# Earlier loads of B, a reordered gate and a two-plane bias product in a fused adaptive-convolution, expert and quantized layer

### What does this kernel compute?

```python
# first block
att  = softmax(MLP(cond))                     # 8 mixing weights per batch entry
aggw = einsum('bk,koi->boi', att, weight)     # one 64x64 matrix per batch entry
agg_b = att @ bias_k
h0   = einsum('boi,bih->boh', aggw, x) + agg_b[:, :, None]
scores = h0 @ Wr.T                            # 64 experts, the best 16 kept
G    = scatter(softmax(top16(scores)))
h    = einsum('nd,krd->nkr', h0, A)           # A: 64 experts of rank 16
x    = x + 2.0 * einsum('nkr,kdr->nd', h * G[:, :, None], B)
# second block
z    = grouped_conv(x, conv_weight, 9 taps) + (cond @ c_weight.T)[:, :, None] + fside[None, :, None]
x    = x + (z @ (qw * sw).T + bias)           # qw: int32
```

### What does the change do?

Three new buffers lie in memory that is idle early: two in the place of `taps`, one in that of `x1_ph`. Pieces 0 to 2 of B go there and are issued ahead of the last four pieces of A; pieces 3 to 6 follow in the `raw` buffers, piece 7 where piece 0 was. Tiles of x are issued each behind the wait that frees its part of `xb`; the taps, the bias and the context come after them. ScalarE's and VectorE's lists are reordered: the exponent and tile 0's second `p_lo` come before most of B's splitting. The `agg_b` product, one fp32 matmul, becomes two fp32r ones over a split of `bias_terms`. Eight filler matmuls become six.

```diff
-            sp.dma_start(taps_raw[:, :, :, :].rearrange("p q g n -> p (q g n)"), conv_taps).then_inc(taps_in, 16)
-            sp.dma_start(sw_bc[:, :], sw.broadcast_to([P, 1])).then_inc(bias_in, 16)
-            sp.dma_start(bias_bc[:, :], bias.broadcast_to([P, NO])).then_inc(bias_in, 16)
+            for n in range(3):
+                load("b", n)
             sp.wait_ge(ctx_sb, 1)
             sp.dma_start(ctx_rows, ctx_own[:, :]).then_inc(ctx_out, 16)
             for n in range(4, JC):
                 load("an", n)
             sp.wait_ge(ctx_out, 16)
+            for n in range(3, 7):
+                load("b", n)
+            sp.wait_ge(sc_t_ps, 1)
+            sp.dma_start(xb[:, 0, :], x[0, :, :]).then_inc(x_in[0], 16)
+            sp.wait_ge(rsw_sb, 1)
+            sp.wait_ge(agg_b_ps, 1)
+            sp.dma_start(xb[:, 1, :], x[1, :, :]).then_inc(x_in[1], 16)
+            sp.wait_ge(sc_ps, 1)
+            sp.wait_ge(agg_lo_sb, T)
+            sp.dma_start(xb[:, 2, :], x[2, :, :]).then_inc(x_in[2], 16)
+            load("b", 7)
+            sp.wait_ge(gates_sb, 1 + P // KX)
+            sp.dma_start(xb[:, 3, :], x[3, :, :]).then_inc(x_in[3], 16)
+            sp.dma_start(taps_raw[:, :, :, :].rearrange("p q g n -> p (q g n)"), conv_taps).then_inc(taps_in, 16)
+            sp.dma_start(sw_bc[:, :], sw.broadcast_to([P, 1])).then_inc(bias_in, 16)
+            sp.dma_start(bias_bc[:, :], bias.broadcast_to([P, NO])).then_inc(bias_in, 16)
             sp.dma_start(ctx_bc[:, :], ctx_rows.rearrange("(one b) o -> one (b o)", one=1)
                          .broadcast_to([P, NB * C])).then_inc(ctx_in, 16)
-            for n in range(4):
-                load("b", n)
-            sp.wait_ge(g_t_ps, 1)
-            for t in range(T):
-                sp.dma_start(xb[:, t, :], x[t, :, :]).then_inc(x_in[t], 16)
-                load("b", JC // 2 + t)
...
                 if n == 0:
                     act.wait_ge(a1_lo_sb, LC)
-                    act.wait_ge(rs_sb, JC)
+                elif n <= 4:
+                    act.wait_ge(rs_sb, n)
...
             xa_lead(7)
+            act.wait_ge(consts, 2)
+            act.activation(ones_r[:, :], ones[:, :], ACT.Copy).then_inc(ones_r_sb, 1)
+            act.wait_ge(bias_terms_sb, 1)
+            act.activation(bias_hi[:, :, :], bias_terms[:, :, :], ACT.Copy).then_inc(bias_hi_sb, 1)
...
             for t in range(T):
                 p_lead(0, t)
-            for n in range(4, JC):
-                row_sum(n)
+            b_lead(0)
+            row_sum(4)
+            row_sum(5)
             p_lead(1, 0)
-            b_lead(0)
-            b_lead(1)
+            row_sum(6)
             act.wait_ge(gate_step, 2)
             act.activation(s_exp, s_exp, ACT.Exp).then_inc(gate_exp, 1)
+            row_sum(7)
+            b_lead(1)
             b_lead(2)
             p_lead(1, 1)
             b_lead(3)
+            b_lead(4)
+            b_lead(5)
             p_lead(1, 2)
             act.wait_ge(g_t_ps, 1)
             act.activation(g_t[:, :], ps[:, G_T, :], ACT.Copy).then_inc(g_t_sb, 1)
+            b_lead(6)
             hg_lead(0, 0)
             hg_lead(0, 1)
-            b_lead(4)
             p_lead(1, 3)
-            b_lead(5)
-            b_lead(6)
             b_lead(7)
...
             p_rest(0, 3)
+            b_rest(0)
...
             last.then_inc(gate_step, 1)
+            p_rest(1, 0)
             dve.wait_ge(gate_step, 4)
...
-            p_rest(1, 0)
-            b_rest(0)
             b_rest(1)
             p_rest(1, 1)
...
             gated_sum(0)
             b_rest(2)
+            b_rest(3)
             p_rest(1, 2)
             dve.wait_ge(g_t_sb, 1)
             gated(0)
             hg_rest(0)
-            b_rest(3)
+            b_rest(4)
             p_rest(1, 3)
-            b_rest(4)
             b_rest(5)
...
-            keep_clock(8)
+            keep_clock(6)
...
-            pe.wait_ge(bias_terms_sb, 1)
-            pe.matmul(ps[:, AGG_B, :], ones[:, :], bias_terms[:, :, :].rearrange("p t n -> p (t n)"),
-                      start=True, stop=True).then_inc(agg_b_ps, 1)
+            pe.wait_ge(ones_r_sb, 1)
+            pe.wait_ge(bias_hi_sb, 1)
+            pe.matmul(ps[:, AGG_B, :], ones_r[:, :], bias_hi[:, :, :].rearrange("p t n -> p (t n)"), start=True, stop=False)
+            pe.wait_ge(bias_lo_sb, 1)
+            pe.matmul(ps[:, AGG_B, :], ones_r[:, :], bias_lo[:, :, :].rearrange("p t n -> p (t n)"),
+                      start=False, stop=True).then_inc(agg_b_ps, 1)
```

More of the change, by code:

```diff
@@ L95, in adaln_ffn_core @@
         late_end = free[0]
+        stage_at = [free[0]]
         stage = sb("stage", [P, 2, KH, P])
+        stage_end = free[0]
+        slots4_at = [free[0]]
         x1_ph = sb("x1_ph", [P, PH, M])
+        x1_ph_end = free[0]
         b_hi = sb("b_hi", [P, JC, D], f32r)
@@ L104, in adaln_ffn_core @@
         early2_at = [b_lo_end - NLATE * D * 2]
+        slots3_at = [free[0]]
         taps = sb("taps", [P, NQ, NG, 2, P], f32r)
+        taps_end = free[0]
         taps_bf = sb("taps_bf", [P, NQ, NG, P], bf16)
@@ L125, in adaln_ffn_core @@
         slots = (raw + [sb(f"slot{i}", [P, L], f32, slots_at) for i in range(JC - NLATE)]
-                 + [sb(f"slot{i}", [P, L], f32, slots2_at) for i in range(JC - NLATE, JC - NLATE + 2)])
+                 + [sb(f"slot{i}", [P, L], f32, slots2_at) for i in range(JC - NLATE, JC - NLATE + 2)]
+                 + [sb(f"slot{i}", [P, L], f32, slots3_at) for i in range(JC - NLATE + 2, JC - NLATE + 4)]
+                 + [sb(f"slot{JC - NLATE + 4}", [P, L], f32, slots4_at)])
+        assert slots3_at[0] <= taps_end and slots4_at[0] <= x1_ph_end
         assert slots_at[0] <= b_hi_end - NLATE * D * 4 and slots2_at[0] <= b_lo_end - NLATE * D * 2
@@ L137, in adaln_ffn_core @@
         assert late_at[0] <= late_end
+        wr_parts = sb("wr_parts", [P, LC, 2 * KX], f32r, xb_at)
         wr_raw = sb("wr_raw", [P, LC, KX], f32, xb_at)
-        wr_parts = sb("wr_parts", [P, LC, 2 * KX], f32r, xb_at)
-        prod = sb("prod", [P, 2, C, NK], f32, xb_at)
+        bias_terms = sb("bias_terms", [P, T, P], f32, xb_at)
+        bias_lo_at = [xb_at[0]]
+        bias_lo = sb("bias_lo", [P, T, P], f32r, bias_lo_at)
         sc_t = sb("sc_t", [P, ROWS], f32, xb_at)
         agg_w = sb("agg_w", [P, T, P], f32, xb_at)
-        bias_terms = sb("bias_terms", [P, T, P], f32, xb_at)
+        prod = sb("prod", [P, 2, C, NK], f32, xb_at)
         assert xb_at[0] <= xb_end
+        bias_hi = sb("bias_hi", [P, T, P], f32r, stage_at)
+        ones_r = sb("ones_r", [P, P], f32r, stage_at)
+        assert stage_at[0] <= stage_end
         mlp_sb = sb("mlp_sb", [P, NB + 2 * HID + 2 + NK], f32, early_at)
@@ L209, in adaln_ffn_core @@
         agg_bf_sb = sem("agg_bf_sb")
+        ones_r_sb, bias_hi_sb, bias_lo_sb = sem("ones_r_sb"), sem("bias_hi_sb"), sem("bias_lo_sb")
         bias_terms_sb, agg_b_ps, agg_b_sb = sem("bias_terms_sb"), sem("agg_b_ps"), sem("agg_b_sb")
@@ L233, in adaln_ffn_core @@
                  (("an", 4), 0), (("an", 5), 1), (("an", 6), 2), (("an", 7), 3)]
-        LOADS += [(("b", n), n % NRAW) for n in range(JC)] + [(("q", n), n % NRAW) for n in range(LC)]
+        LOADS += [(("b", 0), 11), (("b", 1), 12), (("b", 2), 13), (("b", 3), 0), (("b", 4), 1), (("b", 5), 2),
+                  (("b", 6), 3), (("b", 7), 11)]
+        LOADS += [(("q", n), n % NRAW) for n in range(LC)]
         ORDER = [load for load, _ in LOADS]
@@ L514, in _ @@
             hg_lead(1, 1)
+            act.wait_ge(b_lo_sb, JC)
             act.wait_ge(taps_in, 16)
@@ L707, in _ @@
             mix_terms(1)
+            dve.wait_ge(bias_hi_sb, 1)
+            dve.tensor_tensor(bias_lo[:, :, :], bias_terms[:, :, :], bias_hi[:, :, :].bitcast(f32), ALU.subtract).then_inc(bias_lo_sb, 1)
             a_rest(0)
```

### What did one profiled run look like?

The page is one execution under the profiler, slowest core; times in us unless marked ns, Lnnn a source line. Parts: engine busy times, 40 slices in busy tenths (PEclk is TensorE's granted clock), DMA queues, the critical chain, the costliest instruction groups (busy, mean ns, idle before and its releaser), DMA issues.

```text
span 172.3 us, 2108 instructions; the slowest of 8 cores (167.0 to 172.3 us)
## 1 busy us (share of the span) xinstructions
PE 160.1 (93%) x781; PEld 109.7 (64%) x781; DVE 120.4 (70%) x218; ACT 70.0 (41%) x119; POOL 20.3 (12%) x20
## 2 busy tenths in 40 slices
PE   6999999999996999199997999999999999999992
PEld 2467566777545554187764556558558888898881
DVE  1362999967829938335999769969857888878311
ACT  3875995999473022334097640500500220502000
POOL 1000020000000004000043245405003200000000
PEclk9999999999998799858999999999999999999999
DMA  3999999899870007999608947045043108030221
GB/s 69 310 312 329 303 358 336 282 383 236 279 220 0 0 0 247 328 296 359 234 0 261 297 126 171 4 91 152 0 113 80 55 24 219 0 127 0 83 99 61
DMA packets 16332, 29.48 MB, mean 171 GB/s; under 512 B 1218, under 2 KB 9538, under 8 KB 16322
## 3 DMA queue, kind: packets, MB, share of 16 engines
q1 hardware_dynamic: 16322, 29.35, 55.6%
HBM read 25.15 MB, written 4.20 MB: 170 GB/s over the span
## 4 chain that ended last, share of the span: by engine, by line
PE 77%; DMA 10%; ACT 5%; DVE 5%; issue 1%; DVEq 0%; ACTq 0%
PE ps L836 17%; PE ps L959 17%; DMA raw<-b 10%; PE ps L897 8%; PE ps L892 8%; PE ps L893 8%; PE ps L932 5%; PE ps L831 3%; PE ps L880 3%; PE ps L937 2%; PE ps L869 2%; ACT p_hi L413 1%; ACT b_hi L429 1%; ACT raw L408 1%; PE ps L882 1%
## 5 line engine op out<-in xcount | busy, mean ns | idle before, releaser
L892 PE MATMUL ps<-b_hi,hg_hi 128*128 128x512 f32 x64 | 34.7, 542 | 1.3 <-DVE xb L628 1.2
L836 PE MATMUL ps<-a_hi,x_hi 128*128 128x512 f32 x64 | 29.5, 523 | 0.0
L893 PE MATMUL ps<-b_hi,hg_lo 128*128 128x512 f32 x64 | 25.7, 401 | 0.0
L959 PE MATMUL ps<-q_hi,z_lo 128*128 128x512 f32 x64 | 25.2, 394 | 0.0
L959 PE MATMUL ps<-q_hi,z_hi 128*128 128x512 f32 x64 | 25.0, 391 | 0.0
L897 PE MATMUL ps<-b_lo,hg_bf 128*128 128x512 bf16 x64 | 22.4, 388 | 0.0
L836 PE MATMUL ps<-a_hi,x_lo 128*128 128x512 f32 x64 | 21.8, 402 | 0.0
L836 PE MATMUL ps<-a_lo,hg_bf 128*128 128x512 bf16 x64 | 21.2, 392 | 0.0
L454 ACT ACTIVATE z_hi<-z 128x512 fp32r<-128x512 f32 x8 | 4.6, 624 | 39.7 <-DVE z L652 39.7
L360 POOL CAST hg_bf<-hg_hi 128x512 bf16<-128x512 f32 x8 | 8.5, 1092 | 68.8 <-ACT hg_hi L437 68.8
L880 PE MATMUL ps<-agg_hl,p_hi 128*128 128x256 f32 x32 | 10.5, 430 | 5.7 <-DVE p_lo L576 5.7
(11 more groups left out here) (124 smaller groups left out, 267.9 us busy)
## 6 DMA issues: line engine op xcount, KB each, us to landing
raw<-b SPq DMA_DIRECT2D x8, 512.0 KB, 7.4
raw<-q SPq DMA_DIRECT2D x8, 512.0 KB, 5.1
slot<-xa SPq DMA_DIRECT2D x7, 512.0 KB, 10.0
slot<-an SPq DMA_DIRECT2D x4, 512.0 KB, 16.4
raw<-an SPq DMA_DIRECT2D x4, 512.0 KB, 10.5
xb<-x SPq DMA_DIRECT2D x4, 512.0 KB, 9.0
x_phases<-x_ph SPq DMA_DIRECT2D x4, 512.0 KB, 3.9
runs<-x_phases SPq DMA_DIRECT2D x8, 256.0 KB, 4.1
```

Of the source, the lines that this page charges most:

```text
L836: return pe.matmul(ps[:, bank, :], w[:, c, t * P:(t + 1) * P], v, start=(first and part == 0), stop=(final and part == 2))
L892: pe.matmul(ps[:, X1[h], :], hg_hi[:, c, ts], b_hi[:, c, hs], start=(c == 0), stop=False)
L893: pe.matmul(ps[:, X1[h], :], hg_lo[:, c, ts], b_hi[:, c, hs], start=False, stop=False)
L959: last = pe.matmul(ps[:, Y[h], :], w[:, c, :], q_hi[:, c, hs], start=(c == 0 and part == 0), stop=(c == LC - 1 and part == 1))
```

### How fast was the old version?

| what | value |
|---|---|
| median of 3 runs | 176.68 us (175.81 to 188.46) |
| the profiled execution's own time, and its span | 174.14 us, 172.3 us |
| spans of the eight cores in it | 167.0 to 172.3 us |
| TensorE busy | 160.1 us (93%) |
| VectorE, ScalarE, GpSimd busy | 120.4, 70.0, 20.3 us |
| TensorE idle before `mixed` (L880), released by p_lo | 5.7 us in 2 waits |
| TensorE idle before the projection (L892), released by x1 (L628) | 1.2 us |
| chain that ended last: TensorE, DMA, ScalarE, VectorE | 77%, 10%, 5%, 5% |

### Did it help?

Run time went down by 6.2%.

| what | before | after |
|---|---|---|
| undisturbed executions, us | 175.81, 176.48, 176.68 | 165.31, 165.32 |
| ratio of these, 95% interval | | 0.938 (0.928 to 0.948) |
| the profiled execution's time and span, us | 174.14, 172.3 | 165.32, 163.5 |
| spans of the eight cores in it, us | 167.0 to 172.3 | 160.9 to 163.5 |
| TensorE busy, us | 160.1 (93%) | 155.8 (95%) |

In part of the executions of every kernel here some cores are granted a clock near 0.81 for most of the time and take 12 to 23 us longer; times and spans here are of executions and cores without that, save that cores 0 to 3 of the profile before ran at 0.81 between 38 and 50 us.

What follows compares the result with a forecast made beforehand. TensorE was taken to set the time, busy 160.1 of 172.3 us, with the winnable part between 51 and 92 us. The terms summed to about 8.5 us off an ordinary 176.2, giving 167.7 us, between 164.5 and 171.5.

Steps and rivals of the forecast that it cites:

- the waits at 51 and 68 us: TensorE between 51 and 92 us: it stands still twice for p_lo, 1.60 and 4.14 us; the winnable time lies there.
- the first wait: TensorE waits 1.60 us for p_lo before tile 0's mixing; claimed to go with the low clock after it, 3.4 us.
- the second wait: TensorE waits 4.14 us for p_lo before tile 1's mixing; some 1.5 us claimed to stay.
- its slow stretch: After the p_lo wait before tile 0's mixing: granted clock 0.84 over 11 us, about 1.8 us lost, claimed to go.
- the slow stretch after it: After the p_lo wait before tile 1's mixing: clock 0.70 over 6 us, about 1.8 us lost; claimed to get shorter.
- the last piece of B: At the projection: B's last piece no longer holds it up, 0.4 us won.
- the wait for x1: TensorE's 1.2 us wait for x1: claimed to shrink because its VectorE work starts earlier.
- two fewer fillers: Filler matmuls on TensorE: two fewer save up to 0.4 us.
- the two-plane product: The bias product on TensorE: two single-pass products claimed to save 0.4 us.
- the splitting: Splitting of the bias: about 0.9 us on ScalarE and 0.7 on VectorE, priced at 0.3 on the path.
- The base of the sum: The time the sum was taken off: an ordinary 176.2 us, less about 8.5 us.
- The way it could have ended slower: Single load queue delivers tap, bias or B pieces late, ScalarE and TensorE stop longer: about 180 us; slower 0.04.

### Why was the prediction right?

The forecast was 167.7 us with a range of 164.5 to 171.5; 165.3 us was measured. It was right, and the main cause is this: the last four pieces of B were issued behind a wait for the gates in SyncE's list of loads, at which the list stood for 18.1 us. They left 63 to 68 us into the kernel, together with the tiles of x, and TensorE stood still for them. With the lists of ScalarE and VectorE reordered but the loads left late, the kernel took 172.32 us, and with tile 3's `p_hi` moved ahead as well 172.16 us. With B then also moved ahead of that wait, and nothing else, the spans of the cores of full clock fell from 167.0 to 170.5 us to 160.7 to 164.6; in the changed kernel they are 160.8 to 163.8. The changed kernel without its reordering for tile 0 took 165.97 us, against 165.31 with it.

- **That the waits at 51 and 68 us, and the slow clock behind them, are what can be won.** Right. By the start of tile 1's projection, at 82.67 us, TensorE is 9.21 us ahead on the slowest core, 8.70 of them gained from the first wait on, and the last matmul comes 9.24 us earlier.
- **That the reordering removes the first wait and its slow stretch (3.4 us).** The size was nearly right: 1.60 us of wait and 1.47 us of slow stretch went, 3.07 together. The reason was only half right. The order alone does remove the wait, but early loads alone remove it too: with the exponent again behind two pieces of B, TensorE did not wait, because these pieces no longer had to be waited for. Of the two remedies one was enough, so their gains must not be added: some 4 us alone, 0.7 us or nothing on top of the other.
- **That about 1.5 us of the second wait stays, because p_hi and p_lo must follow the last product.** Right: 1.50 us on all eight cores, made of 0.61 us on ScalarE, 0.70 us on VectorE and the time between.
- **That of this wait and the slow stretch after it (4.1 + 1.8 us) about 3 goes.** Too little: 2.65 us came from the wait and 1.50 us by the start of tile 0's projection, 4.15 together. The slow stretch was read in a window that starts at 75 us, but the granted clock was 0.50 from 72 us on. Summed over 72 to 79 us the clock cost some 3.3 us, an estimate from the granted clock of each microsecond, and not 1.8. After the change 1.7 us of this is left.
- **That the second wait hangs on the loads of B.** Right, and moving the conversion alone does not help: in the run that took `p_hi` ahead of the late piece of B the wait on p_lo fell to 1.50 us, and the time stayed at 172.16 us, with 3.5 us of waits on B's next pieces on the slowest core.
- **That the last piece of B (0.4 us) and the wait for x1 (1.2 us) go.** Right: from tile 0's projection to tile 1's TensorE gained 1.48 us, and no wait is left there.
- **That two fewer fillers and the two-plane product save up to 0.8 us, and the splitting costs 0.3.** Not shown. The product itself fell from 0.86 to 0.51 us in the chain, the first real product starts 0.17 us earlier (8.10 to 7.93; it now waits 0.3 us for its data), and TensorE is 0.51 us ahead at tile 0's mixing. But with the old product and eight fillers put back the spans were 161.0 to 163.5 us, no different, and tile 0's mixing began no later; the cores differ there by more than 0.5 us among themselves.
- **The base of the sum.** This is what made the forecast 2.4 us too high: 8.5 us were read from an execution of 174.14 us and taken off ordinary ones of 176.2. Taken off the profiled execution itself, the same 8.5 us would have given 165.6. That this comes so close is partly luck: the sum has 1.15 us too little for the second wait and its slow stretch, 0.3 too much for the first, and nothing for the 0.4 us that the end of the kernel lost. Why the ordinary executions lost more is not shown; what can be seen is that the loss varies, since the second wait ran from 1.50 to 4.14 us over the eight cores of the profile before and is 1.50 us on all of them after.
- **The way it could have ended slower** (the one list of loads delivering something too late) did not come about; with x and the loads behind it held until the gates were transposed, it cost 1 to 3.6 us.

### What carries over to other kernels?

Read the list of loads as one queue: a load that could go stands still behind whatever its neighbour in the list waits for, and here moving B's last four loads ahead of one such wait, in the old buffers, brought the cores to within 0.8 us of the changed kernel. Moving some loads out also helps the one that stays late: the last piece of B left at the same time as before the move and was ready some 5 us or more sooner, on DMA engines that had been idle when it left. When an engine waits for a small conversion, follow the chain past it: making only that conversion earlier moved the wait to the next load and the time by 0.2 us (172.32 to 172.16). When a sum is read from one profiled execution, take it off that execution's time, and look at the spans of the other cores for how much of the loss varies.

### What was not expected?

The same wait does not cost every core the same. After the change TensorE waits 1.50 us on all eight cores, at full clock up to there. On cores 0, 6 and 7 the clock stays at 1.00 and the spans are 160.9, 161.3 and 161.5 us; on cores 1, 2, 3 and 5 it falls to half soon after and the spans are 163.3 to 163.5. (Core 4 keeps 1.00 too and takes 163.0 us: it came to tile 0's mixing 0.9 to 1.7 us later than the others.) Windows of core 0 and of core 2, the same stretch (columns as in the windows above):

```profile
68.00:70.00 2.00, 2.00 (x11) 1.64 (x10) 2.00 (x6) 0.00 (x0) 1.11 (x2) 1.00 0.98 337
70.00:72.00 2.00, 2.00 (x10) 1.66 (x9) 2.00 (x7) 0.00 (x0) 0.16 (x1) 1.00 0.99 356
```

```profile
68.00:70.00 2.00, 2.00 (x9) 1.58 (x9) 2.00 (x2) 0.00 (x0) 2.00 (x2) 0.54 0.45 146
70.00:72.00 2.00, 2.00 (x7) 1.61 (x6) 2.00 (x9) 0.00 (x0) 0.56 (x1) 0.60 0.99 351
```

Core 2 runs 16 matmuls in these 4 us where core 0 runs 21, at granted clocks of 0.54 and 0.60, a mix of 1.2 and 2.4 GHz. From tile 1's mixing to tile 2's core 2 takes 14.19 us and core 0 12.58; so of the 2.16 us by which core 0 starts its last matmul earlier, 1.6 are this dip. The wait is the same; what differs is when it ends: at 65.82 to 66.00 us on cores 0, 6 and 7, at 67.54 on core 4, and at 66.16 to 66.64 on the four cores whose clock falls. The moment in the kernel does not decide it either: in the run with tile 0's old order and early loads the wait ended at 66.09 to 67.93 us on the four cores of full clock, and the clock stayed at 1.00 on all of them. The Trainium skill, "TensorE: Matmul & The Clock Gate", Part 1 ("The HAM clock gate"), says that the clock has a full and a half level and that the watch that switches it runs freely, without being reset by the kernel, so that the moment of a switch varies; the split between the cores, and between these two executions, agrees with that, while no run here shows the watch itself.
